# The product with V between two runs of scores, dense work behind the second run, in a two-layer transformer kernel

## The chip, the cores and the metric

One core of a Trainium2 chip. The metric is the device time of one execution in microseconds. Engines are called as in the profile: PE (TensorE), ACT (ScalarE), DVE (VectorE), POOL (GpSimd), SP (SyncE, which issues DMAs here).

## The reference

Two transformer layers run one after the other over x of 2 sequences, 1024 tokens, 256 channels. Both have 16 heads of 16 channels. Layer 0 is conditioned by a modulation and has a masked attention and an MLP; layer 1 has attention only.

```python
# layer 0
h = _modulate(_layernorm(x), shift_msa, scale_msa)
x = x + gate_msa[:, None, :] * _attention(h, padding_mask, qkv_w, qkv_b, proj_w, proj_b)
h = _modulate(_layernorm(x), shift_mlp, scale_mlp)
h = jax.nn.gelu(h @ fc1_w.T + fc1_b, approximate=True) @ fc2_w.T + fc2_b
x = x + gate_mlp[:, None, :] * h
# layer 1
energy = jnp.einsum('bhqd,bhkd->bhqk', q, k)
att = jax.nn.softmax(energy, axis=-1) / D ** 0.5
out = jnp.einsum('bhqk,bhkd->bhqd', att, v)
h1 = out @ Wp.T + bp + hidden
out = _sln(h1, w, ln_g, ln_b, Wg, bg, Wb, bb) + h1
```

## The kernel before, in words

A unit is one layer of one sequence: units 0 and 1 are layer 0, units 2 and 3 layer 1. A unit has 8 items: 4 groups of 4 heads, each with 2 halves of 512 queries. An item has 8 steps, one for each 128 keys. That makes 256 steps.

In a step, `st` (L588) computes four score tiles, keys on partitions: 51 rows against 512 queries, one per head. Heads come in pairs, one on the lower and one on the upper half of the array's rows. ACT takes the exponential of each (L717) into `prob`, which has two buffers, one per step. `pv` (L603) multiplies V (17 columns, the last of ones) with the four `prob` tiles of the step before; the four heads use four column blocks of the array and add up in the bank `acc` over the item's 8 steps. `evac` (L724) then copies `acc` out on ACT, and `oT` (L612 on PE, L902 and L911 on DVE) transposes and normalises it in step 1 of the next item.

The row maxima of the softmax are worked out ahead, by a second set of score matmuls with queries on partitions: `smax` (L569), four per step, 13 steps ahead of the step that needs them (LEAD), each reduced by DVE (L886). Once per item they are transposed (`mrow`, L576) and stored by DMA as two further rows of the queries (L488), so that `st` subtracts them.

Beside the attention of one unit run the projections, LayerNorms and the MLP of the unit before and the q, k, v of the next: the function `schedule` deals them out to steps as `extra` (L163 to L170): `v` (L557), `qk` (L549), `opT` (L620), `proj` (L629), `lnT` (L539), `fc1` (L641), `fc2` (L651), `rows` (L531).

`schedule` returns one list, and every engine runs the entries that concern it in the order of that list. PE's score, maximum and dense results go to seven banks of PSUM in turn, in plan order (`fills`, L222): an entry waits until the result seven fills before it has been read (`wait_bank`, L379), by ACT's exponential for scores, by DVE's reduction for maxima, by the `taker` for other work. `pv` is not one of these fills. `pv` waits for the four exponentials of its step (L594), for the v projection in items of group 0 (L596), and in an item's first step until `acc` was evacuated (L599). Those that wait for `pv` are the exponential two steps later (L716), the evacuation (L721) and, for the next unit's V, DVE (L877).

The order of a step is the list at L173: two scores, two maxima, two scores, two maxima, the extra work, and behind it `pv` and `evac` (L178 and L180). The last 13 steps have no maxima.

Of the kernel before, what the change touches and what calls it, by code (L numbers as in the profile page):

```python
# [65 lines left out]
def schedule():  # L66

    plan = []

    def norm(u, k):

        return [[("stats", u, k, th)] for th in range(2)] + [
            x for th in range(2) for x in ([("xn", u, k, th)], [("lnT", u, k, th, cc) for cc in range(CC)])]

    def qk(u, j):

        return [("qk", u, j), ("qk", u, j + 4)]

    def after(u):

        def half(th):
            return [[("opT", u, th, cc) for cc in range(CC)]] + pairs("proj", th)

        def pairs(kind, th):
            return [[(kind, u, t), (kind, u, t + 1)] for t in (4 * th, 4 * th + 2)]
        if u >= B:  # L90
            steps = [x for th in range(2) for x in (*half(th), [("stats", u, 1, th)], *pairs("fin", th))]

            return steps if u == UNITS - 1 else [[e] for x in steps for e in x]
        stats0, stats1, xn0, lnT0, xn1, lnT1 = norm(u, 1)
        a0, a1 = half(0), half(1)
        steps = [*a0, stats0 + a1[0], a1[1], xn0 + a1[2], lnT0 + [("bias_in", u, 1, 0)] + stats1]
        for tb in range(TB):
            f = [("fc1", u, tb, k) for k in range(4)]
            g = [("tanh", u, tb, k) for k in range(4)]
            o = [("gelu", u, tb, k) for k in range(4)]  # L100
            steps += [[f[0]], [g[0], f[1]], [o[0], g[1]], [f[2], o[1]], [g[2], f[3]], [o[2], g[3]], [o[3]],
                      [("fc2", u, tb, 0), ("fc2", u, tb, 1)]]
        n = len(steps) - 8 * TB
        steps[n + 1] += xn1 + [("bias_in", u, 1, 1)]
        steps[n + 2] += lnT1
        return steps

    def maxima(step, k):

        u, i, m = step // STEPS, step // KT % ITEMS, 4 * (step % KT) + k  # L110
        if u >= UNITS:
            return []
        return [("smax", u, i, m)] + ([("neg", u, i)] if m == 4 * KT - 1 else [])

    def max_rows(step):

        u, i = step // STEPS, step // KT % ITEMS
        return [("mrow", u, i)] if step % KT == KT - 1 and 0 <= u < UNITS else []


    stats0, stats1, xn0, lnT0, xn1, lnT1 = norm(0, 0)
    plan += [*stats0, ("silu",), *stats1, *xn0, ("mod", 0), *lnT0, ("quarter",), *xn1, *qk(0, 0)]
    plan += [*lnT1, ("qk", 0, 1), ("mask",), ("qk", 0, 5), ("load", 0, 0)]

    stats0, stats1, xn0, lnT0, xn1, lnT1 = norm(1, 0)
    plan += [*qk(0, 2), *stats0, *[("v", 0, t) for t in range(4)], *stats1, *qk(0, 3), *[("v", 0, t) for t in range(4, TT)]]
    plan += [*xn0, ("mod", 1)]

    side = [lnT0, xn1, [("qk", 1, 0)], lnT1, [("qk", 1, 4)]]
    rows = [[("rows", b, k)] for b in range(B) for k in range(2)]  # L130
    for j in (1, 5, 2, 6, 3, 7):
        side += [[("qk", 1, j)], rows.pop(0) if rows else []]
    assert LAG < LEAD
    for step in range(LEAD):
        for k in range(4):
            plan += maxima(step, k)
            if k % 2:
                plan += side.pop(0) if side else []
        plan += max_rows(step - LAG)
    for steps in side:  # L140
        plan += steps
    plan.append(("load", 0, 1))
    for u in range(UNITS):
        last = u == UNITS - 1
        side = [[], []] + (after(u - 1) if u > 0 else [])
        if u == 0:
            side += [[("rows", b, k)] for k in (2, 3) for b in range(B)]
            side += [[("bias_in", b, 0, th)] for b in range(B) for th in range(2)]
        if 0 < u < UNITS - 1:

            stats0, stats1, xn0, lnT0, xn1, lnT1 = norm(u + 1, 0)
            side[-5] += stats0
            side[-3] += xn0
            side[-2] += lnT0
            side += [stats1 + qk(u + 1, 0), xn1, lnT1, qk(u + 1, 1), [], qk(u + 1, 2), [], qk(u + 1, 3)]
            side += [[("bias_in", u + 1, 0, th)] for th in range(2)]
        if last:
            end = after(u)
            side += [[]] * (7 * KT + 2 - len(side)) + end[:6]
        for i in range(ITEMS):  # L160
            for s in range(KT):
                step = u * STEPS + i * KT + s + LEAD
                extra = list(side.pop(0)) if side else []  # L163
                if i == ITEMS - 1 and s > 0 and not last:
                    extra.append(("v", u + 1, s - 1))
                if i == 0 and s == 0 and u > 0:
                    extra.append(("v", u, KT - 1))
                if s == 1 and u * ITEMS + i > 0:
                    extra.append(("oT", *divmod(u * ITEMS + i - 1, ITEMS)))
                extra += max_rows(step - LAG)  # L170
                st = [("st", u, i, s, k) for k in range(4)]
                sm = [maxima(step, k) for k in range(4)]
                plan += [st[0], st[1], *sm[0], *sm[1], st[2], st[3], *sm[2], *sm[3], *extra]  # L173
                if u + i + s > 0:

                    n = u * STEPS + i * KT + s - 1
                    pu, pi, ps = n // STEPS, n // KT % ITEMS, n % KT
                    plan.append(("pv", pu, pi, ps))  # L178
                    if ps == KT - 1:
                        plan.append(("evac", pu, pi))  # L180
                if (u, i, s) == (0, 0, 7):
                    plan.append(("load", 0, 2))
                if (u, i, s) == (0, 1, 3):
                    plan.append(("weights",))
                if (i, s) == (0, 1) and u > 0:
                    plan.append(("load", u, 2))
                if (i, s) == (2, 1):
                    plan.append(("load", u, 3))
                if (i, s) == (5, 6) and not last:
                    plan.append(("load", u + 1, 0))  # L190
                if (i, s) == (6, 1) and not last:
                    plan.append(("load", u + 1, 1))
        assert not side, len(side)
    plan += [("pv", u, ITEMS - 1, KT - 1), ("evac", u, ITEMS - 1), ("oT", u, ITEMS - 1)]
    for steps in end[6:]:
        plan += steps
    return plan
# [18 lines left out]

def build(nc, x, cT, mask, adaT, WgT, WbT, qkvT0, qkvT1, projT0, projT1, fc1T, fc2T, cols, rows, out):
    plan = schedule()

    jobs, taken = {}, {"dve": 0, "act": 0}  # L220
# [947 lines left out]
```

## Time and profile before

| | |
|---|---|
| median of 3 runs | 1042.05 us (1038.43 to 1042.25) |
| the profiled execution | 1040.14 us, its span 1038.3 us |
| granted TensorE clock, mean | 0.985 of full speed |
| busy, share of the span | PE 95%, DVE 77%, ACT 64%, POOL 22% |
| score and maximum matmuls | 1024 and 1024, 238.1 and 317.9 us busy |
| product with V | 2048 matmul instructions, 277.1 us busy |
| exponentials | 1024, 608 ns each, 528.5 us busy |
| reductions of maxima | 1024, 634.8 us busy |

Matmuls run in parts of the array at the same time, so their busy times overlap. The idle time of an engine is read beside the instruction that ended it.

### The profile page before, as it was taken

Reading aid. Unit: us, or ns where it says so; the run is one execution under the profiler, and the core shown is the slowest. Engines: PE = TensorE matmul, PEld = TensorE weight load, DVE = VectorE, ACT = ScalarE, POOL = GpSimd, SP = SyncE. Lnnn points to the kernel's source line nnn. Section 1 sums busy time; section 2 is a strip of 40 time slices with the busy share of each in tenths; the row PEclk is TensorE's granted clock in tenths of the full one; section 3 lists DMA queues with packets and bytes.
Section 4 is the critical chain, followed back from the end, with each engine's and each line's share of the span. In section 5 each row is a group of like instructions: output and inputs, shape, how many; then the busy total and the mean of one; then the engine's idle time right before and its main releaser. Section 6 shows DMA issues by size and latency. Waiting matters only on the chain.

```text
span 1038.3 us, 16236 instructions
## 1 busy us (share of the span) xinstructions
PE 989.5 (95%) x5424; PEld 472.0 (45%) x5424; DVE 800.1 (77%) x1515; ACT 663.1 (64%) x1326; POOL 231.2 (22%) x324
## 2 busy tenths in 40 slices
PE   5898999999999999999999999999999999999995
PEld 3643443334455555554344545555533443434332
DVE  4678899999788666677688976676668889999925
ACT  1133777877558567666666585676567566677783
POOL 5683600000005122113500241122143001100002
PEclk9897999999999999999999999999999999999999
DMA  8635550034200300002713003000028030300001
GB/s 288 155 142 123 133 125 2 2 63 64 52 13 2 62 2 2 1 1 82 179 28 63 2 7 57 1 2 1 1 106 181 1 63 21 68 17 2 2 2 40
DMA packets 27293, 56.03 MB, mean 54 GB/s; under 512 B 5595, under 2 KB 12765, under 8 KB 25545
## 3 DMA queue, kind: packets, MB, share of 16 engines
q1 hardware_dynamic: 26504, 53.29, 21.4%
q10 hardware_dynamic: 708, 1.72, 0.5%
q8 instruction: 43, 0.70, 0.3%
q14 instruction: 38, 0.31, 0.1%
HBM read 35.57 MB, written 18.90 MB: 52 GB/s over the span
## 4 chain that ended last, share of the span: by engine, by line
PE 64%; DVE 11%; issue 7%; POOL 6%; ACT 5%; SPq 4%; DMA 3%; POOLq 0%; ACTq 0%; DVEq 0%
PE acc L603 16%; PE bank L569 15%; PE bank L588 9%; DVE mx L886 7%; PE bank L641 6%; PE bank L651 6%; PE bank L549 4%; PE bank L557 3%; ACT prob L717 2%; SPq L475 2%; POOL gi L1110 2%; PE bank L629 1%; PE bank L612 1%; DMA ks<-k_parts 1%; ACT ge L746 1%
## 5 line engine op out<-in xcount | busy, mean ns | idle before, releaser
L886 DVE TENSOR_REDUCE mx<-bank 128x1 f32<-128x512 f32 x1024 | 634.8, 683 | 123.5 <-PE bank L569 114.5
L717 ACT ACTIVATE prob<-bank 128x512 f32<-128x512 f32 x1024 | 528.5, 608 | 169.1 <-PE bank L588 169.0
L569 PE MATMUL bank<-ks,qs 49*128 49x512 f32 x1024 | 317.9, 437 | 13.1 <-DMA ks<-k_parts 5.3
L603 PE MATMUL acc<-prob,va 128*17 128x512 f32 x2048 | 277.1, 601 | 2.4 <-ACT prob L717 2.4
L588 PE MATMUL bank<-qs,ks 51*128 51x512 f32 x1024 | 238.1, 452 | 2.8 <-DMA qs<-mrow 2.2
L588 PEld LDWEIGHTS bank<-qs,ks 51*128 51x128 f32 x1024 | 104.2, 186 | 237.3 <-ACT prob L717 77.4
L569 PEld LDWEIGHTS bank<-ks,qs 49*128 49x128 f32 x1024 | 139.3, 188 | 134.7 <-ACT prob L717 71.7
L1088 POOL TENSOR_SCALAR mpart<-negm 128x16 fp32r<-128x16 f32 x32 | 6.8, 212 | 385.5 <-DVE negm L893 385.5
L603 PEld LDWEIGHTS acc<-prob,va 128*17 128x17 f32 x2048 | 39.6, 95 | 63.9 <-ACT prob L717 34.1
L549 PE MATMUL bank<-hT,wqkv 128*128 128x512 f32 x128 | 62.6, 630 | 3.2 <-ACT hT L686 3.2
L641 PE MATMUL bank<-hT,wfc 128*128 128x256 f32 x256 | 63.8, 393 | 0.0
L724 ACT ACTIVATE oraw<-acc 128x512 f32<-128x512 f32 x32 | 19.3, 604 | 67.9 <-PE acc L603 66.1
L1109 POOL TENSOR_SCALAR gi<-gi 128x512 f32<-128x512 f32 x32 | 19.8, 618 | 180.8 <-ACT ge L746 180.8
L651 PE MATMUL bank<-wfc,ge 128*128 128x256 f32 x256 | 57.4, 383 | 0.0
L641 PEld LDWEIGHTS bank<-hT,wfc 128*128 128x128 f32 x256 | 46.1, 190 | 14.7 <-ACT prob L717 9.8
L696 ACT ACTIVATE qf<-bank,col 128x512 f32<-128x512 f32 x28 | 19.3, 688 | 52.0 <-PE bank L549 42.5
L651 PEld LDWEIGHTS bank<-wfc,ge 128*128 128x128 f32 x256 | 48.1, 190 | 8.6 <-ACT prob L717 2.5
L745 ACT ACTIVATE gi<-bank,col 128x256 f32<-128x256 f32 x64 | 30.3, 474 | 26.5 <-PE bank L641 26.5
L1110 POOL TENSOR_TENSOR gi<-gi,ge 128x512 f32<-128x512 f32 x32 | 40.9, 1277 | 2.7
L924 DVE TENSOR_TENSOR tmp<-bank,gate 128x256 f32<-128x256 f32 x32 | 13.4, 420 | 34.2 <-PE bank L651 34.2
L1057 POOL TENSOR_TENSOR parts<-qf,parts 128x512 fp32r<-128x512 f32 x30 | 38.4, 1281 | 2.5
L549 PEld LDWEIGHTS bank<-hT,wqkv 128*128 128x128 f32 x128 | 24.0, 199 | 31.9 <-issue 28.4
(87 smaller groups left out, 622.1 us busy)
## 6 DMA issues: line engine op xcount, KB each, us to landing
q_parts<-parts SPq DMA_DIRECT2D x16, 512.0 KB, 2.8
k_parts<-parts SPq DMA_DIRECT2D x16, 512.0 KB, 2.7
qs<-q_parts SPq DMA_DIRECT2D x64, 128.0 KB
ks<-k_parts SPq DMA_DIRECT2D x32, 256.0 KB
qs<-q_parts SPq DMA_DIRECT2D x64, 64.0 KB
ks<-k_parts SPq DMA_DIRECT2D x32, 128.0 KB
xs<-in_x SPq DMA_DIRECT2D x4, 512.0 KB, 10.8
qs<-mrow SPq DMA_DIRECT2D x128, 4.0 KB
```

Source lines behind the costliest of these rows:

```text
L549: mm = pe.matmul(bank_[:, :], wqkv[u // B][:, k, side * C + cc * P:side * C + (cc + 1) * P], hT[:, k, th * 512:(th + 1) * 512], start=(k = ...
L557: mm = pe.matmul(bank_[:, 0:C], hT[:, k, t * P:(t + 1) * P], wqkv[u // B][:, k, 2 * C:3 * C], start=(k == 0), stop=(k == CC - 1))
L569: pe.matmul(wait_bank(pe, e)[:, :], qs[s][rows_, i % 2, h, qt * P:(qt + 1) * P], ks[s][rows_, h, kh * 512:(kh + 1) * 512], start=True, sto ...
L588: pe.matmul(wait_bank(pe, e)[:, :], ks[sl][rows_, h, s * P:(s + 1) * P], qs[sl][rows_, i % 2, h, :], start=True, stop=True).then_inc(st_fu ...
L603: mm = pe.matmul(acc[h * CW:h * CW + VW, :], va[:, s, (i // 2) * HG + h, :], prob[:, (n - 1) % 2, h, :], start=(s == 0), stop=(s == KT - 1 ...
L641: mm = pe.matmul(bank_[:, f * BW:(f + 1) * BW], wfc1[:, k, c0:c0 + P], hT[:, k, tb * BW:(tb + 1) * BW], start=(k == 0), stop=(k == CC - 1))
L651: mm = pe.matmul(bank_[:, 0:C], ge[:, f, t * P:(t + 1) * P], wfc2[:, f, :], start=(f == 0), stop=(f == FC - 1))
L717: act.activation(prob[:, step % 2, h, :], bank_of(e)[:, :], ACT.Exp).then_inc(exp_done, 1)
L745: act.activation(gi[:, (n - 1) % 2, k, :], bank_[:, k * BW:(k + 1) * BW], ACT.Square, bias=b_)
L886: dve.tensor_reduce(mx[:, item(u, i) % 2, h * TQ + qt, kh:kh + 1], bank_of(e)[:, :], AX.X, ALU.max).then_inc(mx_out, 1)
L1057: pool.tensor_tensor(parts[:, k, 1, :], f, parts[:, k, 0, :], ALU.subtract).then_inc(parts_done[k], 1)
L1110: pool.tensor_tensor(g, g, ge[:, 2 * f2:2 * f2 + 2, :], ALU.mult).then_inc(cube_done, 1)
```

## The change

In each step the product with V (of the step before) and the evacuation come after the first two scores and first two maxima. The second two scores and maxima follow it, then the extra work.

```diff
@@ -170,7 +170,7 @@
                 extra += max_rows(step - LAG)
                 st = [("st", u, i, s, k) for k in range(4)]
                 sm = [maxima(step, k) for k in range(4)]
-                plan += [st[0], st[1], *sm[0], *sm[1], st[2], st[3], *sm[2], *sm[3], *extra]
+                plan += [st[0], st[1], *sm[0], *sm[1]]
                 if u + i + s > 0:
 
                     n = u * STEPS + i * KT + s - 1
@@ -178,6 +178,7 @@
                     plan.append(("pv", pu, pi, ps))
                     if ps == KT - 1:
                         plan.append(("evac", pu, pi))
+                plan += [st[2], st[3], *sm[2], *sm[3], *extra]
                 if (u, i, s) == (0, 0, 7):
                     plan.append(("load", 0, 2))
```

## Rows read from the trace of the kernel before

**Rows 1.** The page: busy time of each engine, and the evacuation's group.

```profile
PE 989.5 (95%) x5424; PEld 472.0 (45%) x5424; DVE 800.1 (77%) x1515; ACT 663.1 (64%) x1326; POOL 231.2 (22%) x324
...
L724 ACT ACTIVATE oraw<-acc 128x512 f32<-128x512 f32 x32 | 19.3, 604 | 67.9 <-PE acc L603 66.1
```

**Rows 2.** Stretches of unit 0 and the tail: length, busy PE, PEld, DVE, ACT, POOL.

```profile
89.90:278.50 188.60, 186.87 (x1106) 77.34 (x1106) 168.76 (x288) 138.65 (x275) 21.70 (x42) 0.98 0.30 62
...
989.00:1017.50 28.50, 26.08 (x180) 9.48 (x176) 7.68 (x23) 24.61 (x52) 4.71 (x8) 1.00 0.01 3
```

**Rows 3.** Timeline of a plain step: start, length, engine, line, count, [idle before].

```profile
951.80 10.25 DVE L886 TENSOR_REDUCE mx<-bank 128x1 f32<-128x512 f32 x16 [0.39 <-PE bank L569]
...
958.80 0.50 PE L588 MATMUL bank<-qs,ks 51*128 51x512 f32 x2
...
959.13 0.40 PE L569 MATMUL bank<-ks,qs 49*128 49x512 f32 x2
...
959.33 2.06 ACT L717 ACTIVATE prob<-bank 128x512 f32<-128x512 f32 x4 [0.53 <-PE bank L588]
...
959.60 0.88 PE L569 MATMUL bank<-ks,qs 49*128 49x512 f32 x2
959.98 0.18 PEld L569 LDWEIGHTS bank<-ks,qs 49*128 49x128 f32 x1 [0.29 <-ACT prob L717]
...
960.41 1.05 PE L603 MATMUL acc<-prob,va 128*17 128x512 f32 x8
```

**Rows 4.** The same step's first two exponentials, from a shorter stretch.

```profile
959.33 1.09 ACT L717 ACTIVATE prob<-bank 128x512 f32<-128x512 f32 x2 [0.53 <-PE bank L588]
```

**Rows 5.** Timeline of a step with fc1, after one with fc1 and oT: PE, then ACT.

```profile
319.45 0.60 PE L612 MATMUL bank<-idf,oraw 128*128 128x128 f32 x4
...
320.96 0.50 PE L588 MATMUL bank<-qs,ks 51*128 51x512 f32 x2
...
322.63 1.99 PE L641 MATMUL bank<-hT,wfc 128*128 128x256 f32 x8
324.56 1.05 PE L603 MATMUL acc<-prob,va 128*17 128x512 f32 x8
325.54 0.51 PE L588 MATMUL bank<-qs,ks 51*128 51x512 f32 x2
...
324.67 0.47 ACT L745 ACTIVATE gi<-bank,col 128x256 f32<-128x256 f32 x1 [0.59 <-PE bank L641]
...
326.11 0.61 ACT L717 ACTIVATE prob<-bank 128x512 f32<-128x512 f32 x1
```

**Rows 6.** Timeline of PE before the attention, where dense work and maxima alternate.

```profile
61.79 1.13 PE L531 MATMUL bank<-prob,ge 128*128 128x256 f32 x4
62.85 0.50 PE L569 MATMUL bank<-ks,qs 49*128 49x512 f32 x2
...
76.72 0.73 PE L569 MATMUL bank<-ks,qs 49*128 49x512 f32 x4
77.38 1.99 PE L549 MATMUL bank<-hT,wqkv 128*128 128x512 f32 x4
```

**Rows 7.** Timeline of PE where mrow stands ahead of the product with V.

```profile
949.83 0.30 PE L576 MATMUL bank<-idf,mpart 128*32 128x128 f32 x1
...
951.02 0.50 PE L588 MATMUL bank<-qs,ks 51*128 51x512 f32 x2
```

**Rows 8.** The chain of waits in order of time: fc2 of two consecutive token blocks.

```profile
346.07 7.17 PE bank L651 x32
...
383.03 7.17 PE bank L651 x32
```

**Rows 9.** Timeline of the tail, where no maxima are left: PE, then ACT.

```profile
994.68 0.74 PE L588 MATMUL bank<-qs,ks 51*128 51x512 f32 x4
...
996.68 0.73 PE L588 MATMUL bank<-qs,ks 51*128 51x512 f32 x4
...
993.60 5.94 ACT L717 ACTIVATE prob<-bank 128x512 f32<-128x512 f32 x12
```

## The prediction

> **What bounds the kernel now.** I read the page first: TensorE is busy for 95% of the span [rows 1]. A busy matmul record says little about waiting, so the stages come next [rows 2], and then single steps, cut out of the timeline. The kernel has 256 steps. TensorE's line of work decides everywhere, but the engine is not at its peak: it stands still inside nearly every step.
>
> A **plain step** (nothing but four scores, four maxima and the product with V) is in [rows 3]. I write its times from the start of the first scores, 958.80. Scores and maxima use half of the array's rows each, so they go in pairs. The second pair starts at 0.33, and the fourth (the second maxima) at 0.80. But one of its two matmuls is held until 1.18: its weight load stood idle for 0.29 us behind ScalarE. It takes the bank that the step's first scores left seven fills earlier, and ScalarE's exponential of those starts at 0.53 and takes 0.6. So the product with V starts at 1.61 and the next scores 0.98 later (as 324.56 to 325.54 in [rows 5]): 2.59 us per step, whereas its own chain of four exponentials is no limit (2.06 us in one piece). VectorE's sixteen maxima take 10.25 us, 0.64 each and about 2.5 us per step: close behind, not first.
>
> A step with **dense work** waits once more. In [rows 5] fc1 starts 1.67 after its step's first scores (322.63, scores at 320.96). That is where the second exponential ends: the first two take until 1.62 after the scores [rows 4], and fc1's bank is that of the second scores. So a dense step is 1.67 + its dense time + 0.98: for fc1 1.67 + 1.93 + 0.98 = 4.58.
>
> **What the change does to the order.** Only the product (PE) and the evacuation of its sum (ACT) move. Neither takes a bank of the seven, so each fill has the same bank and the same predecessor. VectorE's, POOL's and SP's queues keep their order, and no DMA moves. The product now stands behind two scores and two maxima, ahead of the other two scores, and dense work comes behind the second run. I count a period from the start of one step's second scores to those of the next.
>
> **Price of a switch.** A run of two pairs and its switch to dense work costs 0.66 us (76.72 to 77.38 [rows 6]), and in [rows 3] a pair follows a pair at 0.235 (0.33 to 0.80 is two of them), so four pairs without a wait would be 0.66 + 2 x 0.235 = 1.13. With dense work the order was run, dense, V; it becomes run, V, run, dense: one entry and exit more, 2 x 0.66 - 1.13 = 0.19 us. Dense work in front of a run costs what it costs in front of V: four matmuls of 256 columns need 1.06 to the next maxima [rows 6], and fc1's eight 1.93 to V [rows 5], which is 8 x 0.216 + 0.2, as 1.06 is 4 x 0.216 + 0.2. So the price of the added switch isn't guessed: it is between 0 (were it hidden behind a wait) and 0.33 (the longest gap that starting a run shows, scores to maxima in [rows 3]), and I take 0.19, worked out from the same kinds of matmul. The Trainium skill, "TensorEngine Tiling (Array Packing)", section Key Properties, says that changing the tiling mode drains TensorE; this speaks against the change, and the trace agrees, with the 0.19 just worked out.
>
> **Dense step after.** Run 0.66, dense D, run 0.66, V 0.98: 2.30 + D, where it was 2.65 + D. **0.37 us less**, if the bank waits are gone. They are: the dense bank's exponential was started before the product, and the exponentials of the second scores have all of D to end in.
>
> **Plain step after.** The product needs all four exponentials of the step before. From the second scores: 0.53 to the first exponential, both done at 1.62 [rows 4], the product at 1.67 (fc1 starts as late behind the same exponential in [rows 5]), 0.98 more: **2.65 to 2.66 us instead of 2.59, so +0.06**. TensorE could do it in 2.1; it waits for ScalarE. VectorE (2.5) has no say. Bounds of this price: -0.1 (VectorE's 2.5) and +0.2 (one more wait of ScalarE's length 0.29 that I don't see). I take +0.06, since both its links are rows of the same instructions.
>
> **The sum**, from the plan's classes of steps:
> - 84 plain steps outside the MLP stages: 84 x 0.06 = +5.0. In 14 of them the evacuation (0.6 us) now stands on ScalarE's queue ahead of the two exponentials that the product waits for; its 0.60 us [rows 1] fill the gap of 0.53 and push the exponentials back by 0.1: 14 x 0.10 = +1.4.
> - 24 steps with a v projection (D 1.06, the shape of [rows 6]): -0.37 each, -0.2 and -0.4 where mrow or oT stands beside it: -8.5.
> - 16 steps with oT alone: V and the next scores came 1.51 after it (319.45 to 320.96 [rows 5]), of which 0.98 is V, so D is 0.53 to 0.59; it was held 0.09 longer by the evacuation, so -0.46 each: -7.4.
> - 13 steps with mrow alone. It shares V's mode, so it cost 949.83 to 951.02 = 1.19 against V's 0.98 [rows 7]. Now it pays its own switches, an estimated 0.37 (between 0.2 and oT's 0.53), but falls into ScalarE's wait: 2.66 against 1.68 + 1.19 = 2.87, -0.2 each: -2.6.
> - 8 steps with opT and 8 with qk: -0.37 each: -6.0. 4 with rows: -0.8.
> - 16 with proj and 8 with lnT: here VectorE carries residuals, statistics and xn besides, up to 4.2 us per step, and limits the gain to some 0.15 to 0.3: -5.2.
> - The eight **MLP groups** (fc1 in steps 1, 2, 4 and 5 of an item, oT behind the first and mrow behind the third, fc2 in step 0), 36.96 us each [rows 8]. ScalarE now has fc1's evacuation (324.67 to 326.11, 1.44 us) in front of the next exponentials, where V covered 0.98 of it. After an fc1 with nothing behind it the first exponential starts 0.11 + 1.44 after the next scores, the second 0.49 later, and fc1 may start when that is done, at 2.70 instead of 2.30: 4.62, nothing gained over 4.58. Behind oT and mrow the evacuation is covered: -0.4 and -0.3. fc1 to fc1 across a plain step -0.01, fc1 to fc2 across two -0.04, fc2 to fc1 -0.37. Together -1.1 per group: -8.9.
> - The **tail**: the last 13 steps have no maxima left to take. Their period was 2.00 (994.68 to 996.68), with twelve exponentials in a row on ScalarE without a gap [rows 9]. After the change the chain second scores, two exponentials, product holds here as well: 2.66. The twelve periods from 989.1 to 1017.5 [rows 2] become 7 x 2.66 + 0.1, mrow and oT 2 x 2.66, opT 2.9, proj 2 x 3.76: 34.4 instead of 28.4, **+6.0**.
>
> Sum: 5.0 + 1.4 - 8.5 - 7.4 - 2.6 - 6.8 - 5.2 - 8.9 + 6.0 = -27.0 us. The profiled execution took 1040.1, its span 1038.3, so 1013.1; the median of the runs is 1.9 above that execution, so between 1013 and 1015: **1014**. Work whose cover goes: the evacuations by ScalarE (priced above) and oT's by VectorE (0.7 us). Behind an oT VectorE is late by 0.3, which delays the next maxima to about 1.2, still ahead of the product at 1.67. What is late next is ScalarE's second exponential, in plain steps, steps after fc1 and the tail. By stage I expect about 184 for [rows 2]'s first stretch and 34.4 for its second.
>
> **Rivals.**
> - *Half the gain* (0.15): the evacuations hold up the first exponentials, and with them the bank of the fourth pair, in v, qk and proj steps as well. For it: V's 0.98 us covered them, and 1.44 us of ScalarE work is uncovered in [rows 5]. Against: v is taken by VectorE, and one qk evacuation is short. The dense savings are 39.4 us of the sum; a third to a half of them lost (13 to 20) makes 1027 to 1034, and I take 1027, as fc1's share is paid already.
> - *Slower* (0.07): the whole saving in dense steps goes, since the fourth pair or the dense bank still meets ScalarE's first exponential, now late by the evacuation in front of it. Then only 5.0 + 1.4 + 6.0 remain: 1052. It decides from 0.20 us of new wait per dense step on (27.0 over 137 such steps leaves no gain); fc1's new wait is 0.4.
> - *The drain decides* (0.03): the waits that I see freed were time that the drain takes anyway. Then each of 142 steps pays 0.19: +27, 1067. This is how the Trainium skill's rule on changing the tiling mode ("TensorEngine Tiling (Array Packing)", Key Properties) would decide alone. Against it: [rows 3]'s weight load is recorded as idle behind ScalarE.
> - *No change* (0.05): a plain period of 2.8 instead of 2.66, from a wait between scores and VectorE, on 112 plain steps adds 16, and VectorE's backlog takes a quarter of the dense gain, 10. VectorE's share is 169 of 189 us in the first stretch [rows 2]. About 1040.
> - *More* (0.05): the product starts with the pair's first exponential done, so that plain steps fall to VectorE's 2.5: 84 + 20 steps x 0.15 less, 998.
>
> **How the numbers follow.** Forecast 0.65. About 0.5% (5.2 us) can be told from no change by measurement of this kernel. Faster by more: 0.65 + 0.15 + 0.05 = 0.85. Within it: 0.05. Slower: 0.07 + 0.03 = 0.10. The unknown prices inside the forecast (plain steps -0.1 to +0.1 on most, the mrow and proj terms) reach 1003 on the low side. On the high side the range takes in the half gain with its own spread, to 1034. Left out: *more*, *slower*, *drain*, *no change*, 0.20.
>
> **What would show it.** In the changed profile: plain periods of 2.66 with the product's weight load idle behind ScalarE, where now the maxima's is; v steps of 3.35 instead of 3.72; fc2 to fc2 35.9 instead of 36.96; tail periods 2.66 instead of 2.0. It is wrong if maxima in v or qk steps still wait for ScalarE, if dense work to scores takes more than 1.06 for four matmuls, or if plain periods leave 2.6 to 2.7.

## The result, and the profile after

| | before | after |
|---|---|---|
| median of 16 runs each, us (lowest to highest) | 1040.34 (1037.05 to 1045.85) | 1035.39 (1031.35 to 1043.30) |
| the profiled execution, us | 1040.14 | 1040.21 |
| its span, us | 1038.3 | 1038.4 |
| its mean granted clock | 0.985 | 0.976 |

The ratio is 0.9945, with a 95% interval of 0.9924 to 0.9965: 0.55% faster, where 2.5% was forecast. The profiled execution of after is 4.8 us above its median, so its stretches are read with care; what may be its own is named below the ledger. Line numbers of after are those of before plus one.

The first line of after's page, to be read against [rows 1]:

```profile
PE 980.7 (94%) x5424; PEld 451.0 (43%) x5424; DVE 803.5 (77%) x1515; ACT 671.7 (65%) x1326; POOL 231.4 (22%) x324
```

And the evacuation among the groups by line (busy, mean ns, idle before and its releaser):

```profile
L725 ACT ACTIVATE oraw<-acc 128x512 f32<-128x512 f32 x32 | 19.1, 598 | 7.6 <-PE acc L604 7.6
```

TensorE's records are 8.8 us shorter with the same 5424 instructions. The evacuation's own time is the same, but the idle time ahead of it fell from 66.1 to 7.6 us: it now stands in the middle of ScalarE's work instead of behind it.

**Plain steps.** The timeline of after, as [rows 3] (start, length, engine, line, [idle before]), and behind it a step with an evacuation:

```profile
947.55 0.50 PE L589 MATMUL bank<-qs,ks 51*128 51x512 f32 x2
...
948.09 2.07 ACT L718 ACTIVATE prob<-bank 128x512 f32<-128x512 f32 x4 [0.59 <-PE bank L589]
...
949.23 0.13 PEld L604 LDWEIGHTS acc<-prob,va 128*17 128x17 f32 x8 [0.31 <-ACT prob L718]
...
950.22 0.50 PE L589 MATMUL bank<-qs,ks 51*128 51x512 f32 x2
...
950.35 0.60 ACT L725 ACTIVATE oraw<-acc 128x512 f32<-128x512 f32 x1 [0.19 <-PE acc L604]
...
950.85 2.06 ACT L718 ACTIVATE prob<-bank 128x512 f32<-128x512 f32 x4
...
952.96 0.50 PE L589 MATMUL bank<-qs,ks 51*128 51x512 f32 x2
```

From the second scores at 947.55 the product waits for ScalarE's second exponential until 949.23, 1.68 later, and the next second scores come at 950.22: a period of 2.66, as forecast. With the evacuation ahead of the exponentials it is 2.74.

**A step with a v projection**, TensorE's timeline:

```profile
540.20 0.50 PE L589 MATMUL bank<-qs,ks 51*128 51x512 f32 x2
540.54 0.40 PE L570 MATMUL bank<-ks,qs 49*128 49x512 f32 x2
540.87 1.13 PE L558 MATMUL bank<-wqkv,hT 128*128 128x256 f32 x4
541.93 0.50 PE L589 MATMUL bank<-qs,ks 51*128 51x512 f32 x2
542.27 0.40 PE L570 MATMUL bank<-ks,qs 49*128 49x512 f32 x2
542.60 1.05 PE L604 MATMUL acc<-prob,va 128*17 128x512 f32 x8
543.58 0.50 PE L589 MATMUL bank<-qs,ks 51*128 51x512 f32 x2
```

No wait is left: run 0.67, dense work 1.06, run 0.67, product 0.98, together 3.38 where it was 3.72. Both of the step's runs pay their switch, 0.67 each with 0.66 forecast. The cost of one more switch is the small part, since the whole step became 0.34 shorter with it. The Trainium skill, "TensorEngine Tiling (Array Packing)", Key Properties, says that a change of the tiling mode drains TensorE. The trace agrees in that a run of two pairs costs 0.67 with its switch, where two pairs behind other pairs cost 2 x 0.235; it doesn't show whether a drain is what takes the difference.

**A step with mrow** shows what was not forecast:

```profile
961.36 0.50 PE L589 MATMUL bank<-qs,ks 51*128 51x512 f32 x2
...
961.89 1.09 ACT L718 ACTIVATE prob<-bank 128x512 f32<-128x512 f32 x2 [0.59 <-PE bank L589]
...
962.01 0.41 PE L577 MATMUL bank<-idf,mpart 128*32 128x128 f32 x2
...
962.70 0.83 PE L570 MATMUL bank<-ks,qs 49*128 49x512 f32 x2
...
963.03 0.18 PEld L570 LDWEIGHTS bank<-ks,qs 49*128 49x128 f32 x1 [0.31 <-ACT prob L718]
...
963.46 1.05 PE L604 MATMUL acc<-prob,va 128*17 128x512 f32 x8
964.44 0.50 PE L589 MATMUL bank<-qs,ks 51*128 51x512 f32 x2
```

The product starts 2.10 after the second scores, not 1.67. It has its exponentials; it stands behind the second maximum, whose weight load is held until 963.03, the end of the second exponential. A plain step has eight fills, and seven banks turn: the next step's second maximum takes the bank of the *first* of the second scores. mrow is a ninth fill between them, so the same maximum takes the bank of the *second* of them. It starts at 1.67, where I had the product start, and the product comes 0.43 behind it. The order of the fills is that of before; what is new is that the product waits behind this maximum. The period is 3.08; 2.66 was forecast, and it was 2.87. A long dense fill covers this wait, a short one (mrow, oT, a single opT) doesn't. A step with oT alone shows the same 2.10, from its second scores at 952.96 (above) to its product, and a period of 3.09:

```profile
955.06 1.05 PE L604 MATMUL acc<-prob,va 128*17 128x512 f32 x8
...
956.05 0.50 PE L589 MATMUL bank<-qs,ks 51*128 51x512 f32 x2
```

**The wait for loads.** TensorE in after, in item 6 of unit 1, where the first maxima of unit 2 are taken (13 steps ahead):

```profile
509.80 0.40 PE L589 MATMUL bank<-qs,ks 51*128 51x512 f32 x2
513.75 0.74 PE L570 MATMUL bank<-ks,qs 49*128 49x512 f32 x2 [3.55 <-DMA ks<-k_parts]
514.42 1.91 PE L604 MATMUL acc<-prob,va 128*17 128x512 f32 x8
516.25 0.79 PE L589 MATMUL bank<-qs,ks 51*128 51x512 f32 x2
```

The same place in before:

```profile
513.03 0.50 PE L569 MATMUL bank<-ks,qs 49*128 49x512 f32 x2 [1.36 <-DMA ks<-k_parts]
```

The keys and queries of the next unit land when the DMAs are through, at 513.0 in before and 513.7 in after; SP had issued the last of them by 507.6 and 508.0. It now gets there sooner (its last scores start at 509.80, before's at 511.17) and only stands longer. The two stretches of after, from the wait and behind it (length, PE, PEld, DVE, ACT, POOL, granted clock, DMA share, GB/s):

```profile
509.20:513.70 4.50, 1.00 (x10) 0.49 (x6) 2.27 (x5) 2.07 (x4) 3.17 (x7) 1.00 0.99 224
513.70:516.30 2.60, 2.55 (x12) 0.43 (x12) 1.29 (x2) 0.00 (x0) 1.12 (x2) 0.53 1.13 351
```

The 16 DMA engines are busy all the while (in before as well, 0.97 to 1.09 from 505 to 514), so between issue and landing it is their work that takes the time. Behind the stand the granted clock is 0.53, nearly all of it at the lower of its two levels, 1.2 GHz, and a product takes 1.83 (514.42 to 516.25) instead of 0.98. A second such stand, of 3.18 us, is at 105.61. All waits of the kind, in the list of waits of after (total, times, longest) and then of before:

```profile
PE bank L570 <- DMA ks<-k_parts: 12.5, 5, 3.8
```

```profile
PE bank L569 <- DMA ks<-k_parts: 5.3, 3, 2.9
```

**The MLP groups.** fc2 to fc2 in after's chain of waits:

```profile
350.51 7.11 PE bank L652 x32
...
386.65 3.44 PE bank L652 x15
```

36.14 instead of the 36.96 of [rows 8]; 35.85 was forecast. **The tail**, TensorE's timeline and the stretch:

```profile
986.22 0.73 PE L589 MATMUL bank<-qs,ks 51*128 51x512 f32 x4
987.89 1.05 PE L604 MATMUL acc<-prob,va 128*17 128x512 f32 x8 [0.94 <-ACT prob L718]
988.88 0.74 PE L589 MATMUL bank<-qs,ks 51*128 51x512 f32 x4
```

```profile
980.90:1015.30 34.40, 27.19 (x180) 9.85 (x176) 8.37 (x23) 26.51 (x52) 4.58 (x8) 1.00 0.04 12
```

A period of 2.66 (986.22 to 988.88) and 34.40 us for the twelve periods, against [rows 2]'s 28.5: just as forecast.

**The ledger.** Each period of both traces, put into the prediction's classes. In after it runs from a step's second scores to the next, in before from its first scores to the next; both hold the same work, since the product stands last in before. (Taken from second scores in before too, no line moves by more than about 0.5, and the sum is -4.3.) A period in which a load is awaited is counted in a line of its own, whatever else it holds.

| periods | before to after, one, us | measured, us | forecast, us |
|---|---|---|---|
| plain, and with evacuation (72) | 2.60 to 2.66; 2.60 to 2.75 | +5.6 | +6.4 for 84 |
| v projection (24) | 3.72 to 3.38 | -8.4 | -8.5 |
| oT alone (15) | 3.34 to 3.08 | -3.8 | -7.4 |
| mrow alone (12) | 2.87 to 3.08 | +2.6 | -2.6 |
| opT, qk, rows (18) | opT pair 3.68 to 3.34, qk pair 6.29 to 5.95 | -5.7 | -6.8 |
| proj and lnT (24) | proj pair 4.58 to 4.24 | -6.3 | -5.2 |
| MLP (60) | group 36.96 to 36.14 | -6.8 | -8.9 |
| tail (12) | 2.0 to 2.66 | +6.0 | +6.0 |
| first maxima of a unit or group, where loads are awaited (10) | | +10.1 | 0 |
| item ends in unit 3, beside VectorE's work (8) | | +1.7 | 0 |
| sum | | -5.0 | -27.0 |

The span didn't get shorter by these 5.0, since this execution was 1.8 us later at its first scores and spent 3.6 us more behind its last product (21.5 for 17.9). It has a stretch at half clock there, 1019 to 1029.3, in which the last projection takes 6.50 us for the 3.69 of before. Of the +10.1, some 3.5 stand at the very start (26.6 us for the first six periods, 23.0 to 23.5 in four of the variants below), and so are this execution's own. The three come to 8.9, more than the 4.8 by which it lies above its median, so a typical execution of after has part of them too. Which part is open, and the end is a candidate. With the new order in the tail, `mrow_first` and `split_load` needed 21.4 to 21.5 behind the last product as after did, `early_after` 22.6, `lead12` 17.9; with the old order there, before and `split_before` needed 17.9, `early_before` and `tail_before` 20.4 to 20.5. Whether the new tail makes the slower end more likely is not shown.

### The profile page after: what moved, and what is told of

Read it like the earlier page. It is cut to its first block, busy times and chain, and to the rows that moved or that the text cites. A ratio compares the mean times of both kernels' runs of the same rounds, so it can differ in the third digit from the quotient of the medians.

```text
span 1038.4 us, 16236 instructions
## 1 busy us (share of the span) xinstructions
PE 980.7 (94%) x5424; PEld 451.0 (43%) x5424; DVE 803.5 (77%) x1515; ACT 671.7 (65%) x1326; POOL 231.4 (22%) x324
## 3 DMA queue, kind: packets, MB, share of 16 engines
q1 hardware_dynamic: 26504, 53.29, 21.5%
## 4 chain that ended last, share of the span: by engine, by line
PE 66%; DVE 12%; issue 7%; DMA 5%; POOL 4%; SPq 4%; ACT 2%; POOLq 0%; ACTq 0%; DVEq 0%
PE acc L604 18%; PE bank L589 13%; PE bank L570 13%; DVE mx L887 7%; PE bank L642 6%; PE bank L652 5%; PE bank L550 3%; DMA ks<-k_parts 3%; PE bank L558 2%; SPq L476 2%; PE bank L540 1%; POOL parts L1058 1%; ACT prob L718 1%; PE bank L613 1%; PE bank L577 1%
## 5 line engine op out<-in xcount | busy, mean ns | idle before, releaser
L887 DVE TENSOR_REDUCE mx<-bank 128x1 f32<-128x512 f32 x1024 | 643.9, 683 | 122.6 <-PE bank L570 118.0
L718 ACT ACTIVATE prob<-bank 128x512 f32<-128x512 f32 x1024 | 540.2, 601 | 217.8 <-PE bank L589 217.5
L570 PE MATMUL bank<-ks,qs 49*128 49x512 f32 x1024 | 267.0, 428 | 16.6 <-DMA ks<-k_parts 12.5
L604 PE MATMUL acc<-prob,va 128*17 128x512 f32 x2048 | 272.9, 605 | 9.1 <-ACT prob L718 9.1
L589 PE MATMUL bank<-qs,ks 51*128 51x512 f32 x1024 | 253.7, 483 | 4.4 <-DVE mx L887 2.0
L589 PEld LDWEIGHTS bank<-qs,ks 51*128 51x128 f32 x1024 | 100.6, 185 | 276.7 <-DVE mx L887 98.0
L570 PEld LDWEIGHTS bank<-ks,qs 49*128 49x128 f32 x1024 | 129.7, 189 | 82.7 <-ACT prob L718 32.9
L604 PEld LDWEIGHTS acc<-prob,va 128*17 128x17 f32 x2048 | 34.1, 95 | 92.0 <-issue 47.4
L630 PE MATMUL bank<-wproj,oT 128*128 128x256 f32 x128 | 35.5, 421 | 0.8 <-ACT oT L730 0.8
```

Source lines behind the costliest of these rows:

```text
L570: pe.matmul(wait_bank(pe, e)[:, :], qs[s][rows_, i % 2, h, qt * P:(qt + 1) * P], ks[s][rows_, h, kh * 512:(kh + 1) * 512], start=True, sto ...
L589: pe.matmul(wait_bank(pe, e)[:, :], ks[sl][rows_, h, s * P:(s + 1) * P], qs[sl][rows_, i % 2, h, :], start=True, stop=True).then_inc(st_fu ...
L604: mm = pe.matmul(acc[h * CW:h * CW + VW, :], va[:, s, (i // 2) * HG + h, :], prob[:, (n - 1) % 2, h, :], start=(s == 0), stop=(s == KT - 1 ...
L630: mm = pe.matmul(bank_[:, 0:C], oT[:, k, t * P:(t + 1) * P], wproj[u // B][:, k, :], start=(k == 0), stop=(k == CC - 1))
L718: act.activation(prob[:, step % 2, h, :], bank_of(e)[:, :], ACT.Exp).then_inc(exp_done, 1)
L887: dve.tensor_reduce(mx[:, item(u, i) % 2, h * TQ + qt, kh:kh + 1], bank_of(e)[:, :], AX.X, ALU.max).then_inc(mx_out, 1)
```

## The experiments

The theory after the result: the order does in most steps what was forecast, and the gain is lost in three places: loads are now awaited longer, the bank turn holds the second maximum behind a short fill, and the tail pays as forecast. The rival: the order itself gives less than the step rows say. Ratios are to before, in the same rounds, with 95% intervals, medians in us. Each edit is made on after, unless it says otherwise.

**1. Loads one step earlier.** Only the place in the plan where the next unit's first load is issued. The same edit on before is the second run.

```diff
-                if (i, s) == (5, 6) and not last:
+                if (i, s) == (5, 5) and not last:
                     plan.append(("load", u + 1, 0))
```

> The changed kernel with the first load of a unit's keys and queries issued one step earlier on SP's queue (step 5 of item 5, ahead of the stores of the third pair of q and k parts). Theory: two of the forecast's gains ended at a fixed time of SP's queue; the waits of the maxima for the keys near 513 and 783 us (3.6 and 1.1 us), and the slow product with V behind each (1.83 instead of 0.98 us), go. About 6 to 7 us less than the changed kernel in these two places, so 0.989 of the kernel before. Rival (the load is delayed by the memory traffic and not by its place in the queue): the waits stay, ratio 0.994 to 0.995.

> The kernel before with the same earlier load. Theory: its own waits for these keys were 1.1 and 1.0 us and cost nothing in the clock, so it gains about 2 us: ratio 0.998. The earlier load is then worth 4 us more after the change than before it. Rival (the load has nothing to do with the change): it gains as much as in the changed kernel, 6 us, 0.994.

Measured: 0.9992 (0.9967 to 1.0017), 1038.63, and on before 1.0033 (1.0010 to 1.0056), 1043.19. A miss. The list of waits of the first:

```profile
POOL parts L1057 <- DMA q_parts<-parts: 25.4, 3, 9.3
...
PE bank L589 <- DMA qs<-mrow: 6.0, 3, 4.0
PE bank L570 <- DMA ks<-k_parts: 5.5, 3, 3.0
```

The wait for keys fell from 12.5 to 5.5 us, but SP's queue was busy with loads when the parts of queries were to be stored: POOL waited for those stores for 25.4 us instead of 8.3, and TensorE 6.0 instead of 1.2 for the rows of maxima, which SP issues too. At the place itself the wait is gone (the period of 7.03 us became 2.66), and five periods later one of 2.66 became 7.71. The wait only moved to the next thing on the same queue.

**2. The old order in the tail.**

```diff
+                rest = [st[2], st[3], *sm[2], *sm[3], *extra]
+                mid = step < UNITS * STEPS
+                if not mid:
+                    plan += rest
                 if u + i + s > 0:
...
-                plan += [st[2], st[3], *sm[2], *sm[3], *extra]
+                if mid:
+                    plan += rest
```

The condition leaves out the steps that have no maxima any more.

> The changed order everywhere but in the last 13 steps, which have no maxima and get the order of before. Theory: there the changed order costs a chain of two exponentials and the product, 2.66 us a step, against 2.0 by ScalarE's throughput; giving it back saves 6 us, ratio 0.989. Rival (the last steps only move idle time ahead of the closing work): same as the changed kernel, 0.994 to 0.995.

Measured: 0.9875 (0.9845 to 0.9904), 1026.61. The stretch of the tail:

```profile
977.00:1005.50 28.50, 24.92 (x172) 8.90 (x165) 8.38 (x23) 25.07 (x52) 4.30 (x6) 1.00 0.06 19
```

28.5 again, as before the change. The tail's +6.0 is confirmed by undoing it alone.

**3. The new order only where it pays.** `mixed` uses it in steps with long dense work (v, fc1, fc2, proj, qk, rows, lnT, a pair of opT) and in the step behind one whose dense work ScalarE evacuates; 132 steps. Plain steps, oT, mrow and the tail keep the old one. `mixed_mlp` adds every step from the first fc1 to fc2.

```diff
+                kinds = [e[0] for e in extra]
+                long = any(k in ("v", "fc1", "fc2", "proj", "qk", "rows", "lnT") for k in kinds) or kinds.count("opT") == 2
...
+                mid = long or act_before or mlp
+                act_before = any(k in ("fc1", "qk", "lnT", "opT", "rows") for k in kinds)
+                mlp = "fc1" in kinds or (mlp and "fc2" not in kinds)
```

> The changed order only in the 132 steps that hold long dense work, or follow one with dense work that ScalarE reads; the order of before in the plain ones, in those with oT or mrow alone and in most of the tail. Theory: the v, proj, fc, opT and qk steps keep their 0.33 us each (some 26 us in all), plain steps go back from 2.66 to 2.59, oT and mrow steps back to 3.34 and 2.87, and the late loads take some 5 to 8 us of it: ratio 0.979 to 0.984. Rival (the gain of dense steps is only time borrowed from the plain steps behind them): plain steps behind dense ones get longer by what those won, ratio 0.994 to 1.0.

> The mixed order with all steps of the MLP stages in the changed order, its two plain steps between fc1 and fc2 too. Theory: the mixed order lost 0.94 us in each of eight groups at the step where it went back to the order of before with fc1's evacuation in front of the exponentials; without that, ratio 0.990 - 0.007 = 0.982 to 0.984. Rival (the loss belongs to the tanh and not to the order): 0.990 again.

Measured: mixed 0.9900 (0.9872 to 0.9927), 1029.25, a smaller gain than expected; mixed_mlp 0.9805 (0.9765 to 0.9844), 1022.87, a little more. In mixed each return to the old order inside an MLP group costs 0.94 us. TensorE and ScalarE at one of them:

```profile
371.69 2.08 ACT L727 ACTIVATE prob<-bank 128x512 f32<-128x512 f32 x4
371.79 0.49 PE L598 MATMUL bank<-qs,ks 51*128 51x512 f32 x2
...
372.35 0.18 PEld L579 LDWEIGHTS bank<-ks,qs 49*128 49x128 f32 x1 [0.27 <-ACT prob L727]
372.84 0.19 PEld L598 LDWEIGHTS bank<-qs,ks 51*128 51x128 f32 x2 [0.30 <-ACT prob L727]
```

ScalarE, late by fc1's evacuation, starts its four exponentials at 371.69, and fills wait for their banks one by one. Without those returns the MLP stretches of units 1 and 2 took 147.8 us instead of 152.6 and 151.1. Unit 0 behind its start needed 138.4 in both, against 141.3 in after: what the new order loses in plain and mrow steps is given back there. The steps with oT lose by it, since they gained 0.25 each in the new order (3.34 to 3.08) and go back to 3.34.

**4. Dense work ahead of the second run.**

```diff
-                plan += [st[2], st[3], *sm[2], *sm[3], *extra]
+                plan += [*extra, st[2], st[3], *sm[2], *sm[3]]
```

> The changed kernel with the dense work ahead of the second run (scores, maxima, V, dense, scores, maxima): one switch less than in the changed kernel. Theory: what dense work behind the second run gives is cover for that run's two exponentials; ahead of it, it covers nothing, every period is 1.67 + 0.98 + D, the v steps take 3.7 us and not 3.38, and the sum is that of before plus plain steps, evacuations and tail: some 12 us above the kernel before, ratio 1.010 to 1.015. Rival (the switches of tiling mode are what counts): it beats the changed kernel by 0.19 us per dense step, 0.97.

Measured: 1.0491 (1.0456 to 1.0526), 1094.65, slower than any theory had it. The v step was as worked out, 3.72, but others were not: fc1 steps 5.17 to 5.38 (4.24 to 4.39 in after), the plain step behind them mostly 3.69 (3.00), a pair of proj up to 4.70 (4.24). Of the 55 us between the first scores and the last that it is longer than after, 37 lie in the MLP groups. TensorE's weight loads for the product wait for exponentials:

```profile
PEld acc L604 <- ACT prob L718: 92.1, 252, 1.7
```

92.1 us in 252 waits, where after has 44.6 in 114. That the second scores come later, and ScalarE's work on them with it, fits the direction, but no run isolates it: why an fc1 step loses a whole microsecond stays open.

**5. mrow ahead of the product** (within the first run's mode, as in before), to test the bank turn.

```diff
-                extra += max_rows(step - LAG)
...
-                plan += [st[0], st[1], *sm[0], *sm[1]]
+                plan += [st[0], st[1], *sm[0], *sm[1], *max_rows(step - LAG)]
```

> The changed kernel with mrow (the transpose of the maxima) ahead of the product with V, whose mode it shares, and not behind the second run. Theory: a short fill behind the second run shifts the turn of the banks, so that the next step's second maximum takes the bank of the second exponential (ready at 1.67) and V comes 0.43 behind it; ahead of V it costs 0.2 us: mrow steps 3.08 to 2.87, 13 times, 2.7 us or ratio 0.992. Rival (the time is mrow's own matmuls and switches): nothing changes, 3.08.

Measured: 0.9971 (0.9943 to 0.9999), 1039.02. A step with mrow, TensorE:

```profile
932.20 0.50 PE L588 MATMUL bank<-qs,ks 51*128 51x512 f32 x2
...
933.33 0.54 PE L569 MATMUL bank<-ks,qs 49*128 49x512 f32 x2
933.87 0.30 PE L576 MATMUL bank<-idf,mpart 128*32 128x128 f32 x1
933.89 0.62 PE L603 MATMUL acc<-prob,va 128*17 128x512 f32 x3
...
935.07 0.50 PE L588 MATMUL bank<-qs,ks 51*128 51x512 f32 x2
```

The second maximum is through before 1.67; now mrow itself takes the bank that comes free then (933.87), and the product follows at once instead of 0.43 later. The period went from 3.08 back to before's 2.87 (932.20 to 935.07): the fill between second scores and maxima was the cause. The total did not profit measurably. Each unit's MLP stretch took 149.0 us instead of 147.6, and the tail 1.3 more, which this execution lost in 3.3 us at half clock (991.1 to 994.4). For the MLP part is read off: mrow no longer covers the evacuation of the fc1 in front of it, and the next fc1 step is 4.63 long, by the prediction 4.62 for an uncovered one, instead of 4.39. So the step's mechanism is shown, and a worth for the whole kernel is not.

**6. All four scores, the product, then the maxima.**

```diff
-                plan += [st[0], st[1], *sm[0], *sm[1]]
+                plan += st
...
-                plan += [st[2], st[3], *sm[2], *sm[3], *extra]
+                plan += [*sm[0], *sm[1], *sm[2], *sm[3], *extra]
```

> All four scores first, then the product with V, then the four maxima and dense work. Theory: the product waits for exponentials that were issued a whole step ago, and the maxima and dense work cover the new ones, so neither the wait for the second exponentials nor that of a bank is left: plain steps fall to VectorE's 2.45 us, dense steps keep 2.3 + D, oT and mrow steps lose 0.4, the tail is that of before. Some 45 to 55 us in all, late loads and slower clock take 5 to 10 of it: ratio 0.955 to 0.965. Rival (VectorE or the bank of the first maximum holds the last of four scores): plain steps at 2.6 or more, 0.98.

Measured: 1.0079 (1.0055 to 1.0104), 1049.72. The rival had the period right (2.6 or more), though not the ratio, which it put at 0.98. Four maxima in a row wait for the banks that VectorE still reads:

```profile
PEld bank L570 <- DVE mx L887: 157.9, 258, 1.4
```

157.9 us in 258 waits, against 11.7 in 32 in after. VectorE had been "close behind, not first"; with the maxima in one block TensorE's next ones wait for its reads, and most plain periods are 2.67 to 2.86.

**7. Less lead.** The maxima's lead over the scores, on after and on `mixed_mlp`:

```diff
-LEAD = 13
+LEAD = 12
```

> The changed kernel with maxima taken 12 steps ahead and not 13. Each unit's first maxima then come one step (2.66 us) later, and nothing on SP's or POOL's queue stands in a new place ahead of the loads that they wait for. Theory: SP issues a group's 15 loads in 8.4 us behind the last stores, at a time that the change of order doesn't move, so dense steps that got faster only arrive earlier: with one step more of slack the waits for the keys (2.3 to 3.1 us between item 6 and 7 of unit 1, 1.5 to 2.0 in unit 2) shrink to below 1 us each, and the clock stays up. With some 2 us fewer of maxima ahead of the first step: 5 to 6 us, ratio 0.988 to 0.990. Rival (the waits are the memory's, not the queue's): only the 2 us at the start, 0.993.

> The mixed order with the MLP stages in the changed order, and 12 steps of lead. Theory: the late keys cost it 3.6 and 1.5 us (between items 6 and 7 of units 1 and 2); they go, 2 us go at the start, and one tail step with maxima costs 0.6 more: 5 to 6 us below the mixed_mlp run, ratio 0.975. Rival (as in the run above): 0.979 to 0.980.

Measured: 0.9940 (0.9917 to 0.9962), 1033.48, which is after's own ratio; on `mixed_mlp` 0.9877 (0.9843 to 0.9912), 1026.40, where that order alone had 0.9805. Both are misses. In the first the waits for keys fell, but the rows of maxima now come late:

```profile
PE bank L589 <- DMA qs<-mrow: 9.0, 10, 3.3
...
PE bank L570 <- DMA ks<-k_parts: 5.0, 2, 3.4
```

As in 1, a wait for one transfer became a wait for another.

**8. The load in two parts.** Each group's load is issued as keys with the first half of the queries, then the second half, and the two have semaphores of their own, so that the first item's maxima need not wait for queries that only the second reads. On after, on before and on `mixed_mlp`. Cut to its core:

```diff
-                    pe.wait_ge(loaded[s], 16 * loads(u, i // 2))
+                    pe.wait_ge((loaded, loaded_1)[i % 2][s], (32, 16)[i % 2] * loads(u, i // 2))
```

> The changed kernel with each group's load in two parts with a semaphore each: first the keys and the queries of the first half, then the queries of the second half, which only the group's second item needs. No part of the engines' order is touched. Theory: part of the changed order's gain is lost in waiting for keys that land at their own time (3.6 us at 513, 1.1 at 783, 1 to 3 at 105, and half the clock for 3.4 us and more behind each). With 5 of 15 issues and a third of the bytes behind the part that is waited for, it lands 2.5 us earlier: 5 to 6 us in the three places, ratio 0.989. Rival (what is lost there was only the slower clock of this execution): 0.994.

> The kernel before with the split load. Theory: its own waits for keys were 1.1 and 1.4 us and one that cost the clock nothing, so it gains 2 to 4 us, ratio 0.996 to 0.998, where the changed kernel gained 9: the change made the load late, and some 6 us of the forecast's miss lie there. Rival (the load was as costly before the change): it gains 9 us as well, 0.991, and the miss lies elsewhere.

> The mixed order with the MLP stages in the changed order (0.9805) and the same split load. Theory: its waits for keys are 2.9 us and less in three places; 4 to 5 us go: ratio 0.976. Rival: 0.980 to 0.981.

Measured: on after 0.9856 (0.9827 to 0.9885), 1028.28; on before 0.9978 (0.9960 to 0.9996), 1039.90; on `mixed_mlp` 0.9761 (0.9732 to 0.9791), **1018.16**, which beats both kernels. The waits of the first:

```profile
PE bank L590 <- DMA qs<-mrow: 2.3, 2, 1.3
...
PE bank L571 <- DMA ks<-k_parts: 1.1, 2, 0.9
```

This settles what the loads took. The same repair is worth 0.9978, 2.3 us, where TensorE came late enough for the loads, and 0.9945 to 0.9856, 9.3 us, where the change made it early. The difference of 7 us (the intervals leave some 4 either way) was saved in the steps and lost again at the loads, waiting and at the lower clock behind the wait. The traces say the same: the ten periods of the ledger's line for loads are 10.6 us shorter than in after (3.5 of them at the start, after's own), every other line is within 0.1 of after's but the tail, 1.2 longer where this execution is at half clock (969.6 to 972.8). The whole stretch 507 to 516 of this kernel, where after stood still and then ran slowly, is full:

```profile
507.00:516.00 9.00, 9.00 (x58) 3.39 (x54) 8.13 (x14) 6.33 (x14) 0.37 (x1) 1.00 0.92 167
```

## Why the prediction was wrong

**What held.** The plain period of 2.66 with the product waiting for ScalarE; the evacuation's push (0.09 against 0.10); the 0.66 of a run with its switch (0.67), and with it v steps and opT, qk and proj pairs at -0.34 (-0.37 forecast, though its own two sums, 2.65 + D and 2.30 + D, differ by 0.35); the tail, +6.0. The dense part of the order does what the sum said.

**What failed, by its terms.**

1. *"No DMA moves."* True of the order, but the step that failed is the silent one behind it: that 27 us taken out of steps come off the end. The next unit's loads land at their own time, since the DMA engines were already full there. The trace of before showed it: 1.36 us of idle time at 513.03, behind a load. A wait that is there already takes up what is saved ahead of it, as long as its transfer lands when it did. Measured +10.1 in this execution, 3.5 of it its own; by experiment 8, about 7.
2. *The bank turn behind oT and mrow.* "Behind an oT ... next maxima to about 1.2, still ahead of the product at 1.67" and "falls into ScalarE's wait: 2.66". I kept the plain step's turn of eight fills, and did not shift it by the ninth, though the turn was the same before the change. The second maximum waits to 1.67 and the product to 2.10. -7.4 became -3.8, and -2.6 became +2.6: 8.8 us. That is more than the 7 or so of the loads. Experiment 5 shows it for mrow; for oT it is read from the same times, and was not isolated.
3. *The MLP group,* -1.1 forecast and -0.82 measured, 2.1 us in all. The evacuation does not only hold the next fc1's bank, as priced. The product of the plain step behind an fc1 needs all four exponentials. These start 1.55 after the scores that end fc1 (366.45 to 368.00 in the same trace) and take 2.07, so that the product starts at 370.12 and the step is 3.01 long (368.10 to 371.11), where 2.66 was counted. The steps with fc1 and fc2 gained 0.19 to 0.44 each, these two plain steps lost 0.37 each.
4. *Item ends in unit 3,* +1.7: VectorE's work there (residuals, statistics) is the limit, which was allowed for in proj and lnT steps only.

Items 1 to 4 come to 22.7 us, and 22.0 lie between -27.0 and -5.0; small terms of both signs are the rest. These are the sums of one execution, 3.5 of whose +10.1 are its own; what a typical one loses in their place, at its end perhaps, is not shown.

**The rivals.** The 1035.4 measured lie between the far end of *half the gain* (1034) and *no change* (about 1040). The mechanism of *half the gain*, evacuations ahead of the exponentials, is there in item 3 at 2 us, not at 13 to 20: v, qk and proj steps show none of it. *Slower* would have had the fourth pair wait in dense steps; the v step shows no such wait, but the mechanism is that of item 2 in steps with short fills, where I had not looked for it. *The drain decides* is out: 24 v steps are 0.35 shorter each, not 0.19 longer. *No change* was near in size, by a mechanism that is not there: plain periods are 2.66, not 2.8. *More* is out by the same 2.66, where it had 2.5. No rival had a transfer that is awaited today and would be awaited longer, though the profile of before held its wait.

## What to carry to other kernels

Before the gain of a step is summed over a kernel, look for waits behind transfers further on: each one, however short today (1.36 us here, 3.55 after), takes the time saved ahead of it unless its transfer moves too, and moving it a place on a full queue made something else late here (experiment 1). When work moves past others that share a ring of banks, count the ring anew for every kind of step, the short extra fills above all; a plain step's turn says nothing about the step with one fill more. And an order can be chosen by step: new where the work in it is long enough to cover the wait, old where it isn't, gave 1022.9, and 1018.2 with the loads cut in two.

## What the runs showed of the hardware

TensorE's clock made short stands cost twice. Behind the 3.55 us in which it waited for keys the granted clock was 0.53 for 2.6 us, and the product took 1.83 instead of 0.98 us. At the end, where TensorE works in short pieces between the other engines, after's execution was at the lower level (1.2 GHz) from 1019 to 1029.3 and before's was not: sixteen matmuls of the last projection took 6.50 and 3.69 us. It differs between kernels whose orders at the end are the same or nearly so: 21.5 us behind the last product in after and 17.9 in `lead12`, 17.9 in before and 20.5 in `early_before`. So differences of this size at the end of a single profiled execution say little about a change.
